# New orders of work on all five engines, and half of the warm-up products, in an attention and mixture-of-experts block

**Profile.** The page is one execution under the profiler, slowest core; times in us unless marked ns, Lnnn a source line. Parts: engine busy times, 40 slices in busy tenths (PEclk is TensorE's granted clock), DMA queues, the critical chain, the costliest instruction groups (busy, mean ns, idle before and its releaser), DMA issues.

```text
span 138.2 us, 3389 instructions; the slowest of 8 cores (136.1 to 138.2 us)
## 1 busy us (share of the span) xinstructions
PE 126.4 (91%) x1174; PEld 101.1 (73%) x1174; DVE 99.1 (72%) x281; ACT 79.9 (58%) x196; POOL 57.3 (41%) x73
## 2 busy tenths in 40 slices
PE   6899299999779759999999999999999999999992
PEld 4798279997447649777579867599678686977791
DVE  5437986868999928998668979889986756434132
ACT  7456865755451148675547867558667366675310
POOL 5274184997156016763009793043301000933200
PEclk9999959999999999999999999999999999999999
DMA  3999203710361095003625945400000096000111
GB/s 65 191 269 307 108 26 90 190 40 12 114 193 33 7 232 112 2 18 108 169 63 143 205 116 133 101 4 2 5 5 0 2 245 139 2 2 5 38 38 38
DMA packets 7217, 12.34 MB, mean 89 GB/s; under 512 B 1131, under 2 KB 5409, under 8 KB 6433
## 3 DMA queue, kind: packets, MB, share of 16 engines
q1 hardware_dynamic: 6864, 12.05, 34.1%
q10 hardware_dynamic: 337, 0.09, 0.4%
HBM read 9.91 MB, written 2.15 MB: 87 GB/s over the span
## 4 chain that ended last, share of the span: by engine, by line
PE 68%; DMA 8%; DVE 7%; issue 6%; POOL 4%; ACT 3%; SPq 1%; DVEq 0%; POOLq 0%
PE gu_bank L463 16%; PE y_bank L621 12%; PE pv_bank L567 11%; PE a_bank L532 10%; PE v_bank L542 8%; DMA const<-consts 5%; PE a_bank L521 3%; PE v_bank L463 3%; DMA rows<-shift 3%; POOL hidden L977 2%; ACT rows L688 1%; DVE neg_max L876 1%; PE v_bank L579 1%; POOL rows L946 1%; PE v_bank L594 1%
## 5 line engine op out<-in xcount | busy, mean ns | idle before, releaser
L735 ACT ACTIVATE probs<-a_bank 128x512 f32<-128x512 f32 x64 | 36.8, 598 | 18.5 <-PE a_bank L532 17.7
L876 DVE TENSOR_REDUCE neg_max<-v_bank 128x2 f32<-128x512 f32 x64 | 42.7, 685 | 4.6 <-PE v_bank L542 3.9
L977 POOL TENSOR_TENSOR hidden<-hidden_u,gates_b 128x256 f32<-128x256 f32 x40 | 28.4, 736 | 33.3 <-DVE hidden_u L898 18.7
L542 PE MATMUL v_bank<-rows 123*128 123x256 bf16 x128 | 24.5, 275 | 1.9 <-DVE neg_max L876 1.4
L532 PE MATMUL a_bank<-rows 125*128 125x256 bf16 x128 | 24.3, 274 | 2.1 <-DMA rows<-shift 1.9
L463 PE MATMUL gu_bank<-xnT_high,weights_high 128*128 128x256 f32 x80 | 25.3, 316 | 0.7 <-DVE hidden_u L898 0.7
L890 DVE SCALAR_TENSOR_TENSOR act<-tanh,gu_bank 128x256 f32<-128x256 f32 x40 | 16.5, 414 | 11.0 <-ACT tanh L756 10.8
L756 ACT ACTIVATE tanh<-gu_bank 128x256 f32<-128x256 f32 x40 | 15.3, 383 | 15.2 <-PE gu_bank L463 14.4
L621 PE MATMUL y_bank<-const,hidden 128*128 128x128 f32 x160 | 23.2, 276 | 0.0
L463 PE MATMUL gu_bank<-xnT_low,weights_high 128*128 128x256 f32 x80 | 22.6, 282 | 0.0
L463 PE MATMUL gu_bank<-xnT_high,weights_low 128*128 128x256 f32 x80 | 22.5, 281 | 0.0
(11 more groups left out here) (86 smaller groups left out, 163.1 us busy)
## 6 DMA issues: line engine op xcount, KB each, us to landing
gates_b<-gates_dram SPq DMA_DIRECT2D x6, 576.0 KB, 7.2
const<-consts SPq DMA_DIRECT2D x6, 256.0 KB, 8.7
parts_dram<-parts SPq DMA_DIRECT2D x4, 384.0 KB, 3.5
rows<-parts_dram SPq DMA_DIRECT2D x8, 192.0 KB
rows<-parts_dram SPq DMA_DIRECT2D x4, 256.0 KB
const<-consts SPq DMA_DIRECT2D x1, 704.0 KB, 11.0
rows<-parts_dram SPq DMA_DIRECT2D x4, 128.0 KB
out<-result SPq DMA_DIRECT2D x4, 128.0 KB, 1.7
```

Source lines behind the costliest of these rows:

```text
L542: last = mm(dst[:, t * S:(t + 1) * S], qrows[b % DEPTH][0:SCAN_ROWS, s, t * P:(t + 1) * P], krows[b % DEPTH][0:SCAN_ROWS, s, :], start=Tru ...
L735: act_fn(probs[:, s % PB, :, :], src[:, :].rearrange("p (t s) -> p t s", t=T), ACT.Exp, scale=SCALE).then_inc(a_free, 1)
L876: v.tensor_reduce(neg_max[:, half, at, :], src[:, :].rearrange("p (t k) -> p t k", t=T), AX_X, ALU.max, negate=True).then_inc(v_free, 1)
L977: g.tensor_tensor(hidden[:, ch, :], hidden_u[:, n % HU, :], gates_b[b % DEPTH][:, min(ch, PAIRS), :], ALU.mult).then_inc(hidden_done, 1)
```

**Starting point.**

- median of 3 runs: 141.12 us (140.08 to 141.16)
- span of the profiled execution: 138.2 us (cores 136.1 to 138.2)
- TensorE (PE) busy: 126.4 us, 91%, 1174 products
- VectorE (DVE) busy: 99.1 us, 72%
- ScalarE (ACT) busy: 79.9 us, 58%
- GpSimd (POOL) busy: 57.3 us, 41%
- chain of waits that ended last: PE 68%, DMA 8%, DVE 7%, issue 6%, POOL 4%, ACT 3%
- warm products: 64, 9.0 us busy

**Computes.**

```python
xn = layernorm(x)
# attention
q, k, v = rope(xn @ wq.T), rope(xn @ wk.T), xn @ wv.T
probs = softmax(q @ k.T / sqrt(8))
attn = (probs @ v) @ wo.T
# experts
scores, inds = top_k(softmax(xn @ Wg.T), 2); scores /= sum(scores)
h = silu(xn @ We_gate) * (xn @ We_up)            # 16 experts, 64 wide each
y = sum(scores * (h @ We_down)[inds])
shared = (silu(xn @ Ws_gate.T) * (xn @ Ws_up.T)) @ Ws_down.T
out = x + attn + y + sigmoid(xn @ Wsg.T) * shared
```

**Patch.** The times at the top of the kernel go, and the order of every engine is written out as a list. A step is a name with its batch (or chunk) and index: scan.0.3 is the fourth head of batch 0. The instructions of a step and their waits are made by the same code, from the new lists. The warm steps are four instead of eight: before, four stood ahead of xnT.0, two ahead of vg.0, one between vg.0 and rope.0.0, and one between rope.0.1 and up.0; now one stands behind xnT.0 and three behind up.1. ScalarE's pad.0.1 was its first step, and pad.0.0 stood ahead of vg.0; now pad.0.0 is the first step, and pad.0.1 stands behind vg.0. VectorE's gating of batch 0 stood ahead of rope.0.0 and is now behind parts.0.0. On TensorE thirteen scans of batch 0 stood ahead of max.0.0, now eight, and all sixteen ahead of main.0.0, now twelve. On the queue of SyncE load_gates.1 stood ahead of send_shift.1.0.1 and is now behind it. The diff, cut:

```diff
-NORM_AT = (-123.98, -56.28, -30.14, -14.9)
-PREP_AT = (-61.03, -28.69, -1.5, 19.08)
-GATE_AT = (-54.8, -17.89, 3.79, 46.8)
-SCAN_AT = (-11.65, 8.6, 33.52, 53.82)
-MAIN_AT = (5.79, 32.24, 54.55, 73.19)
-TAIL_AT = (13.62, 38.12, 69.48, 149.02)
-SCAN_STEP = (0.91, 0.87, 0.66, 1.24)
-MAIN_STEP = (1.06, 0.72, 0.96, 1.75)
-UP_AT = (-50.97, -46.28, -34.33, -28.8, -27.83, -20.23, -18.21, -15.62, -13.99, -12.02, -9.21, -6.57, -2.93,
-         -0.72, 0.08, 9.55, 9.67, 13.46, 14.31, 22.81, 27.99, 32.78, 34.13, 38.6, 41.96, 42.99, 52.63, 54.93,
-         58.61, 62.52, 62.8, 66.49, 70.07, 75.83, 78.85, 80.2, 84.36, 86.65, 92.88, 93.63)
-DOWN_AT = (-15.91, -15.87, -14.04, 0.35, 1.99, 2.16, 3.18, 11.24, 15.36, 15.74, 19.34, 19.9, 28.02, 35.13,
-           36.03, 36.12, 51.26, 56.09, 57.35, 60.09, 63.56, 65.08, 67.71, 73.99, 82.97, 85.99, 87.99, 95.96,
-           98.77, 100.47, 109.49, 113.58, 117.99, 149.28, 154.94, 167.55, 170.2, 173.85, 182.39, 189.05)
-ACT_LAG = 1.29
-HIDDEN_LAG = 2.35
-GATED_LEAD = 4.0
-PARTIAL_LAG = 0.65
-ROUND_AT = (-75.46, -56.11, -39.08, -47.47, -27.25)
-SPLIT_AT = (-126.51, -53.11, -36.33, -27.43, -20.47)
-PAD_AT = (-72.65, -140.62, -78.45, -6.69, -155.62, 27.49)
-WARM_AT = (-128.88, -122.7, -103.95, -148.6, -52.26, -122.01, -93.59, -64.44)
-NORM_OFF = (-18.27, -9.17, -2.65, 6.68, 10.53, -1.59)
-GATING_OFF = (-7.76, -3.55, -2.3, 2.56, 5.61, 9.74, 10.39, 11.1, 13.61)
-PREP_OFF = (-0.28, 8.16, -3.98)
-PARTS_OFF = (9.23, 13.59, 16.5, 16.19, 19.78)
-STORE_OFF = (-1.32, 0.59)
-GATES_OFF = (5.84, 28.93, 33.77, 44.07, 23.36, 39.46)
-MAX_OFF = (4.41, 4.74, 5.24, -14.17)
-SEND_GATES = 14.27
-PV_OFF = (2.43, 2.7)
-TAIL_OFF = (16.54, 32.28, 59.26, 57.7, 95.51)
-PE_STEPS = steps_of_pe()
+PE_ORDER = """
+xnT.0 warm.0 vg.0 rope.0.0 rope.0.1 up.0 up.1 warm.1 warm.2 warm.3 xnT.1 up.2 vg.1 up.3 rope.1.0 rope.1.1 up.4
+gates_b.0.3 gates_b.0.0 up.5 up.6 gates_b.0.1 gates_b.0.4 up.7 up.8 gates_b.0.2 xnT.2 scan.0.0 scan.0.1 up.9
+scan.0.2 down.0 scan.0.3 down.1 scan.0.4 vg.2 scan.0.5 up.10 rope.2.0 gates.1 scan.0.6 up.11 xnT.3 scan.0.7
+up.12 rope.2.1 max.0.0 down.2 down.3 scan.0.8 scan.0.9 up.13 scan.0.10 down.4 scan.0.11 main.0.0 up.14 scan.0.12
+main.0.1 scan.0.13 main.0.2 down.5 scan.0.14 main.0.3 scan.0.15 main.0.4 down.6 rope.3.0 rope.3.1 up.15 max.0.1
+main.0.5 scan.1.0 down.7 scan.1.1 pv.0.0 scan.1.2 main.0.6 scan.1.3 main.0.7 up.16 scan.1.4 main.0.8 scan.1.5
+main.0.9 up.17 scan.1.6 main.0.10 main.0.11 scan.1.7 pv.0.1 main.0.12 scan.1.8 up.18 max.1.0 main.0.13 scan.1.9
+pv.0.2 scan.1.10 down.8 scan.1.11 main.0.14 main.0.15 scan.1.12 up.19 main.1.0 main.1.1 scan.1.13 scan.1.14
+pv.0.3 scan.1.15 main.1.2 scan.2.0 main.1.3 up.20 max.1.1 main.1.4 scan.2.1 main.1.5 up.21 scan.2.2 main.1.6
+scan.2.3 down.9 main.1.7 scan.2.4 pv.1.0 pv.1.1 vg.3 scan.2.5 main.1.8 scan.2.6 up.22 scan.2.7 down.10 out.0
...
+up.36 wo.1.1 main.3.10 main.3.11 down.26 out.2 down.27 main.3.12 main.3.13 down.28 down.29 up.37 wo.1.0
+main.3.14 main.3.15 up.38 pv.3.2 pv.3.3 outT.2 up.39 down.30 wo.2.1 down.31 out.3 down.32 wo.2.0 down.33 down.34
+down.35 outT.3 down.36 down.37 down.38 down.39 wo.3.1 wo.3.0
+"""
+ACT_ORDER = """
+pad.0.0 moment.0 xn.0 xnT.0 round.0 vg.0 pad.0.1 tanh.0 moment.1 round.1 parts.0.1 xn.1 tanh.1 parts.0.3 xnT.1
+gap_exp.0 round.2 tanh.2 round.3 round.4 vg.1 tanh.3 tanh.4 gates_b.0.3 gates_b.0.0 moment.2 tanh.5 tanh.6
+gap_exp.1 gates_b.0.1 xn.2 tanh.7 parts.1.1 tanh.8 gates_b.0.4 moment.3 gates_b.0.2 xn.3 xnT.2 tanh.9 parts.1.3
+tanh.10 vg.2 tanh.11 gates.1 tanh.12 xnT.3 max.0.0 send_shift.0.0.0 tanh.13 parts.2.1 main.0.0 main.0.1 main.0.2
+parts.2.3 main.0.3 tanh.14 main.0.4 max.0.1 send_shift.0.1.0 main.0.5 tanh.15 send_gates.1 main.0.6 main.0.7
+tanh.16 main.0.8 main.0.9 gap_exp.2 main.0.10 main.0.11 heads_t.0.0 tanh.17 parts.3.1 tanh.18 max.1.0
+send_shift.1.0.0 main.0.12 main.0.13 main.0.14 main.0.15 parts.3.3 main.1.0 main.1.1 tanh.19 main.1.2
+heads_t.0.1 main.1.3 tanh.20 max.1.1 main.1.4 main.1.5 main.1.6 tanh.21 main.1.7 send_shift.1.1.0 vg.3 tanh.22
...
+DVE_ORDER = """
+norm.0.0 norm.0.1 split.0 rope.0.0 rope.0.1 norm.1.0 norm.1.1 parts.0.0 gating.0.0 act.0 hidden_u.0 parts.0.2
+gating.0.1 act.1 gating.0.2 hidden_u.1 parts.0.4 gating.0.3 act.2 norm.2.0 hidden_u.2 gating.0.4 gating.0.5
+gating.0.6 rope.1.0 norm.2.1 act.3 gating.1.0 hidden_u.3 act.4 norm.3.0 hidden_u.4 rope.1.1 gating.1.1
+gating.1.2 act.5 act.6 hidden_u.5 gating.1.3 hidden_u.6 act.7 norm.3.1 hidden_u.7 act.8 gating.1.4 hidden_u.8
+gating.1.5 scan.0.0 scan.0.1 scan.0.2 gating.1.6 scan.0.3 scan.0.4 act.9 scan.0.5 hidden_u.9 act.10 rope.2.0
+hidden_u.10 scan.0.6 act.11 scan.0.7 hidden_u.11 rope.2.1 max.0.0 act.12 scan.0.8 scan.0.9 hidden_u.12 scan.0.10
+scan.0.11 gating.2.0 scan.0.12 scan.0.13 scan.0.14 scan.0.15 act.13 hidden_u.13 rope.3.0 rope.3.1 act.14 max.0.1
+scan.1.0 scan.1.1 hidden_u.14 act.15 scan.1.2 scan.1.3 hidden_u.15 scan.1.4 scan.1.5 gating.2.1 act.16 scan.1.6
...
+POOL_ORDER = """
+pad.1.1 pad.1.0 rstd.0 pad.2.0 xnT_low.0 rstd.1 split.1 xnT_low.1 split.2 split.3 rstd.2 split.4 parts.1.0
+gated.0 rstd.3 gated.1 parts.1.2 xnT_low.2 gated.2 parts.1.4 gated.3 gated.4 gated.5 parts.2.0 gated.6 xnT_low.3
+parts.2.2 gated.7 parts.2.4 gated.8 parts.3.0 pad.2.1 gated.9 parts.3.2 parts.3.4 gated.10 gated.11 gated.12
+gated.13 gated.14 gated.15 gated.16 gated.17 gated.18 gated.19 gated.20 gated.21 gated.22 gated.23 gated.24
...
+SP_ORDER = """
+store_parts.0 load_rows.0 store_parts.1 send_shift.0.0.1 load_rows.1 store_parts.2 send_shift.0.1.1 load_rows.2
+send_shift.1.0.1 load_gates.1 send_shift.1.1.1 store_parts.3 load_rows.3 send_shift.2.0.1 send_shift.2.1.1
+load_gates.2 send_shift.3.0.1 send_shift.3.1.1 load_gates.3 store_out.0 store_out.1 store_out.2 store_out.3
+"""
+
+def steps(order):
+
+    return [(name, *map(int, index)) for name, *index in (token.split(".") for token in order.split())]
+
+
+PE_STEPS = steps(PE_ORDER)
 
 
 def fills(names):
 
-    return {step: at for at, step in PE_STEPS if step[0] in names}
-
-
-V_FILLS, A_FILLS = fills(("scan", "rope", "max", "out", "wo")), fills(("main", "xnT", "vg", "gates", "gates_b", "outT"))
+    return [step for step in PE_STEPS if step[0] in names]
+
+
+V_FILLS = fills(("scan", "rope", "max", "out", "wo"))
+A_FILLS = fills(("main", "xnT", "vg", "gates", "gates_b", "outT"))
 V_INDEX = {step: i for i, step in enumerate(V_FILLS)}
 A_INDEX = {step: i for i, step in enumerate(A_FILLS)}
...
 def steps_of_act():
...
-    return in_order(steps)
+    return steps(ACT_ORDER)
...
-            for _, (name, *index) in PE_STEPS:
+            for name, *index in PE_STEPS:
```

More of the change, by code:

```diff
@@ new lines @@
+main.1.9 down.11 main.1.10 scan.2.8 main.1.11 up.23 max.2.0 main.1.12 main.1.13 scan.2.9 up.24 scan.2.10
+main.1.14 scan.2.11 main.1.15 up.25 down.12 scan.2.12 pv.1.2 pv.1.3 scan.2.13 scan.2.14 up.26 gates.2 scan.2.15
+main.2.0 scan.3.0 main.2.1 down.13 scan.3.1 main.2.2 up.27 down.14 main.2.3 scan.3.2 main.2.4 up.28 down.15
+main.2.5 main.2.6 scan.3.3 up.29 max.2.1 main.2.7 scan.3.4 down.16 scan.3.5 outT.0 pv.2.0 pv.2.1 main.2.8
+scan.3.6 out.1 main.2.9 main.2.10 down.17 scan.3.7 main.2.11 up.30 main.2.12 main.2.13 scan.3.8 down.18 scan.3.9
@@ new lines @@
+up.31 max.3.0 main.2.14 main.2.15 scan.3.10 down.19 up.32 gates.3 pv.2.2 pv.2.3 main.3.0 scan.3.11 scan.3.12
+main.3.1 up.33 down.20 main.3.2 scan.3.13 scan.3.14 main.3.3 down.21 main.3.4 down.22 scan.3.15 main.3.5 wo.0.1
+main.3.6 down.23 max.3.1 outT.1 down.24 main.3.7 up.34 wo.0.0 down.25 pv.3.0 pv.3.1 main.3.8 main.3.9 up.35
+up.36 wo.1.1 main.3.10 main.3.11 down.26 out.2 down.27 main.3.12 main.3.13 down.28 down.29 up.37 wo.1.0
+main.3.14 main.3.15 up.38 pv.3.2 pv.3.3 outT.2 up.39 down.30 wo.2.1 down.31 out.3 down.32 wo.2.0 down.33 down.34
@@ new lines @@
+parts.2.3 main.0.3 tanh.14 main.0.4 max.0.1 send_shift.0.1.0 main.0.5 tanh.15 send_gates.1 main.0.6 main.0.7
+tanh.16 main.0.8 main.0.9 gap_exp.2 main.0.10 main.0.11 heads_t.0.0 tanh.17 parts.3.1 tanh.18 max.1.0
+send_shift.1.0.0 main.0.12 main.0.13 main.0.14 main.0.15 parts.3.3 main.1.0 main.1.1 tanh.19 main.1.2
+heads_t.0.1 main.1.3 tanh.20 max.1.1 main.1.4 main.1.5 main.1.6 tanh.21 main.1.7 send_shift.1.1.0 vg.3 tanh.22
+main.1.8 main.1.9 main.1.10 main.1.11 tanh.23 max.2.0 main.1.12 heads_t.1.0 main.1.13 main.1.14 tanh.24
@@ new lines @@
+main.1.15 send_shift.2.0.0 gap_exp.3 tanh.25 gates.2 main.2.0 main.2.1 tanh.26 send_gates.2 main.2.2 tanh.27
+main.2.3 main.2.4 tanh.28 main.2.5 main.2.6 max.2.1 heads_t.1.1 main.2.7 send_shift.2.1.0 tanh.29 outT.0
+main.2.8 main.2.9 main.2.10 main.2.11 heads_t.2.0 main.2.12 tanh.30 main.2.13 max.3.0 main.2.14 send_shift.3.0.0
+main.2.15 tanh.31 gates.3 main.3.0 heads_t.2.1 tanh.32 main.3.1 tanh.33 main.3.2 main.3.3 main.3.4 main.3.5
+main.3.6 send_gates.3 max.3.1 send_shift.3.1.0 tanh.34 outT.1 main.3.7 main.3.8 tanh.35 main.3.9 main.3.10
@@ new lines @@
+main.3.11 tanh.36 main.3.12 heads_t.3.0 main.3.13 tanh.37 main.3.14 main.3.15 tanh.38 outT.2 tanh.39 heads_t.3.1
+outT.3
+"""
```

(45 more changed lines are left out.)

**Effect.** The kernel now needs 3.5% less time.

The new kernel takes 135.63 us (median of 4 runs, 134.74 to 137.55) against 140.6 us for the kernel before in the same comparison (139.73 to 141.16). The ratio is 0.9647, with a 95% interval of 0.9556 to 0.9737. In some executions of a kernel two or more cores run nearly all of it at a granted clock of 0.82 to 0.88 and take 145 to 152 us; ratios and intervals leave such executions out wherever others exist.

The account below looks back on a forecast made before the run. TensorE was taken to bound the kernel from about 50 us on. Sum: 141.1 - 2.5 + 0.5 - 1.0 + 0.5 = 138.6, with something for earlier rows 138.3 us, range 134.8 to 141.6.

Parts of the forecast that it names:

- TensorE's idle stretch before 50 us: From 31.8 to 50 us, shift rows travel while scans go on; 2.5 of TensorE's 4.04 us idle expected back.
- A new order gains nothing: From about 50 us TensorE is busy 29.34 of 30 us, so a new order gains nothing there and can lose.
- The earlier rows: First batch's rope and sum ahead of gating: sum some 1.5 us earlier, rows with it, taking 138.6 to 138.3 us.
- The warm groups: Cold start at 6.4 us loses 0.5 us on vg and ropes; groups filling the gap behind up.1 gain 1.0 us.
- New waits: In the full stretch, from about 50 us on, 0.5 us of loss was allowed for new waits on TensorE.
- The strongest way to slower: load_gates.1 behind a batch 1 shift row; if TensorE waits 5 us in the full stretch, 143.5 us; slower over 1%: 0.14.

**Why the prediction was right, and which of its terms were off.**

The main cause of the gain of 5.0 us (140.6 to 135.63 us) is the start of the first batch's main products among its own scans. With the first maxima put back behind thirteen scans and the mains behind all sixteen, on top of the old warm groups, the new lists take 140.06 us instead of 136.86: 3.2 us. The rest is the warm groups: with the eight old ones alone the new kernel takes 136.86 us instead of 135.63, 1.2 us by the medians (1.6 us by the ratios of both to the kernel before, 0.9647 and 0.9764), with intervals that overlap. With both put back the ratio to the kernel before is 0.9995 (0.9941 to 1.0049), so all the other moves of the five lists bring nothing by themselves; but the early mains need some of them, as the last paragraph of this part shows. The prediction forecast 138.3 us, a gain of 2.8 us from a base of 141.1 us, and so little more than half of what was measured. It had the place and the mechanism of the largest term; the warm term came out larger than predicted, but not by its reasons, and what it read as the strongest danger was a misreading.

**TensorE's idle stretch before 50 us.** The prediction took 2.5 us back from the 4.04 us that TensorE idled from 31.8 to 50 us, since shift rows could travel while scans go on. Right in place and mechanism, 0.7 us too small. Scans have to be read by VectorE (683 ns each), mains by ScalarE (596 ns each). With late mains and else the same lists (the old warm groups in both), one kind follows the other, and from 30 to 50 us ScalarE works 10.16 us, VectorE 17.84 us and TensorE 18.35 us; with early mains they work 12.05, 19.48 and all 20.00 us, and TensorE starts 183 products instead of 159. The kernel before starts 136 there, but the step from 136 to 159 is no gain: the new lists only do this work later, for from 16.7 to 31.8 us TensorE starts 129 products and is busy 12.39 us, where it had 149 products and 14.35 us (all on undisturbed cores, those whose clock stayed at 1.00).

The busy share hid part of the room. On the slowest cores 165 products instead of 116 fit into the 18.2 us from 31.8 to 50 us: 12 pv products and 53 of other kinds more, 16 gate products fewer. At 62 ns for a pv or gate product and 115 ns for another that is some 5.8 us of work, an estimate, in a stretch whose idle time was 4.04 us. A product of this stretch starts 110 to 120 ns after the one before it where nothing holds it up, and is counted busy for about 280 ns, so that short gaps don't show as idle.

**"A new order gains nothing" from 50 us on.** That step was argued from 29.34 busy us in 30, and it held within about 1 us. The new kernel starts 313 products there instead of 287, but 36 more of them are pv products, at 62 ns each, and ten fewer are of other kinds: about 1 us of work more, by estimate, at 29.69 busy us. With late mains the same lists start 294 products there, with early ones 305, and there too the difference lies in the pv products (96 and 108).

**The earlier rows.** The sum of the first rope was expected 1.5 us earlier, worth 0.3 us together with the rows. VectorE does finish the first parts about 1.4 us earlier on undisturbed cores, but its first scan result comes no sooner (32.3 us against 32.2). With late mains the new lists win nothing, although they have the earlier parts. No gain of this term can be seen.

**The warm groups.** The prediction had 0.5 us lost by a cold start and 1.0 us gained by the filled gap, 0.5 us net; the medians differ by 1.2 us. That it came out on the side forecast, and larger, is in part luck, for neither reason carries it. The cold start is there: the first eight warm products take 239 ns each, the later ones 116 ns. It costs nothing, since two groups that stood between vg, rope and up are gone: with the old groups the gates, the parts and the first exponential come 0.5 us later on undisturbed cores. The gap behind up.1 is where the clock fell before: on the slowest core TensorE idled 1.81 us and 0.70 us, and then ran at 1.2 GHz from 17.5 to 20.9 us (granted clock 0.51). In the profile of the new kernel no core fell there; with the old groups three of eight did. But of these three, the two that kept their clock near the end took 130.0 and 131.4 us, against 131.4 to 132.7 us for the four whose clock never fell: nothing is lost by it in the new lists. In the kernel before, the three cores that fell there took 137.3 to 138.2 us, the others 136.1 to 136.8, so about 1 us was lost; but in the new kernel the slowest cores fall near 120 us instead, and their mean clock is 0.985 to 0.987 where it was 0.988. So the clock gives nothing back on the slowest core. About 0.5 us of the 1.2 is the earlier start of gates and parts; the rest is open. The Trainium skill, page "TensorE: Matmul & The Clock Gate", section "What's actually happening", describes the low clock as the default state which activity releases, with a monitor that runs free of the kernel's start. The trace is in line with it: with the old groups all eight cores idled 1.81 us in this gap, and only three fell.

**New waits.** 0.5 us was allowed, in the full stretch. The one of note lies behind it. The store of batch 0's result was issued at 109.62 us behind two gate loads of 576 KB each (the first at 107.48 us) and landed 8.35 us later, where the median of four stores is 2.1 us; batch 1's result waited 3.44 us for it, TensorE idled 2.15 us, and the clock was 0.54 from 119.6 to 123 us. The Trainium skill, page "DMA: Bandwidth & Descriptors", section "Queues, rings and completion order", says that each DMA engine takes the descriptors of a ring in their order. The trace is in line with it: the store landed at 117.97 us, and the gates ahead of it had just landed when GpSimd went on at 117.86 us. A second result buffer takes this wait away and gives an undisturbed core under 1 us (129.9 to 130.8 us against 130.3 to 131.8), as such a core idled only 0.29 to 0.98 us there. What the wait costs the slowest core, by its clock, is open.

**The strongest way to slower** was a later load of batch 1's gates, for which GpSimd was said to wait 13.3 us already. That was a misreading: in the kernel before, this wait ends at 117.37 us and is for the gates of batch 3; for those of batch 1 GpSimd had no wait. (Its price of 5 us on top of the forecast of 138.3 us makes 143.3 us, where 143.5 was put down.) The gates do come later: GpSimd waits 5.95 us for those of batch 1, 22.70 us for batch 2 and 12.36 us for batch 3. But TensorE is busy 29.69 of 30 us from 50 to 80 us and 30.00 of 30 us from 80 to 110 us, so the first two waits aren't paid for, and the third was there before.

**Not sufficient alone.** In the old lists the same early mains gave 142.22 us against 140.24 (ratio 1.0143, 1.0035 to 1.0251): batch 0's first exponential came 5.3 us earlier, batch 1's at 71.25 us as before at 71.20. One pv step moved ahead of 50 us, and of all other products TensorE started eight fewer from 30 to 80 us, so that nothing was gained by then. A try at moving the later batches too took 150.19 us by starving TensorE (255 products from 50 to 80 us against 290). So the early start pays only in lists that can use it, and which of their other moves let them is not shown.

**What to carry to other kernels.**

Where two kinds of products are read by two different engines, begin the second kind while the first still runs, so that both readers work at once: here ScalarE's work from 30 to 50 us grew from 10.16 to 12.05 us and VectorE's from 17.84 to 19.48 us. Count products started in a window beside its busy time, but kind by kind: before 50 us a busy share hid room, and behind it 26 more products were only about 1 us of work. And test a piece of a schedule both ways, alone in the old one and undone in the new one: here undoing it cost 3.2 us and adding it alone gained nothing.

**What the runs showed of the hardware.**

The same program on eight cores didn't fall to the low clock in the same places. In one execution of the new kernel cores 2, 3 and 5 fell near 120 us and took 133.6 to 133.7 us, the others 130.3 to 131.8 us. The three had idled 1.84 to 2.15 us just before, the five others 0.29 to 0.98 us. But the length of a gap doesn't settle it: with the mains late and the old warm groups, one core idled 2.25 us at the same place and kept a clock of 1.00, and another fell after 1.75 us. As the slowest core counts, such a gap costs the kernel about 2 us (133.7 against 131.8 us, the longer wait included), even when most cores pass it unharmed.
